# A language-model tower with routed experts on one core: who writes the empty rows, how rows are doubled, and how results are read back

**Trace summary.** One profiled execution on the slowest core, in us unless ns is written; L12 is line 12 of the kernel. 1 busy time (PEld: TensorE's weight loads), 2 busy tenths in 40 slices (PEclk: granted clock), 3 DMA queues, 4 the chain that ended last, 5 costly groups with the idle time before them and its releaser, 6 DMA issues.

```text
span 186.6 us, 3296 instructions
## 1 busy us (share of the span) xinstructions
PE 138.7 (74%) x838; PEld 95.9 (51%) x838; DVE 114.0 (61%) x433; ACT 77.4 (41%) x239; POOL 100.9 (54%) x131
## 2 busy tenths in 40 slices
PE   5179899989978799757988569989999999700000
PEld 2054334435535555437434239889999999600000
DVE  3926353264947967945678853877667776344734
ACT  1143012251283094082106236889988778400000
POOL 8900000202222678776847777777787877777600
PEclk9955999999999999995899957999999999975555
DMA  2377899700000101101100146345555611256743
GB/s 62 88 340 340 254 331 289 264 0 5 0 0 0 31 17 44 43 28 48 43 28 28 57 99 128 94 124 123 137 135 139 155 52 54 79 167 187 218 137 101
DMA packets 21136, 20.85 MB, mean 112 GB/s; under 512 B 3351, under 2 KB 18573, under 8 KB 20861
## 3 DMA queue, kind: packets, MB, share of 16 engines
q1 hardware_dynamic: 13648, 13.31, 25.1%
q0 software_dynamic: 2528, 5.20, 8.0%
q10 hardware_dynamic: 4940, 2.13, 4.4%
HBM read 11.21 MB, written 9.41 MB: 111 GB/s over the span
## 4 chain that ended last, share of the span: by engine, by line
PE 26%; POOL 15%; issue 8%; ACT 8%; DMA 6%; DVE 5%; ACTq 2%; POOLq 1%; SPq 1%; DVEq 0%
PE bank L1153 10%; PE bank L1143 9%; POOL slots L441 8%; ACT stage L522 5%; POOL results L454 4%; PE bank L1134 2%; DMA xt<-slots 2%; DMA results<-y_sb,dest 2%; ACTq L575 2%; DMA slots<-stage,slot_of 1%; ACT buf_a L504 1%; PE bank L977 1%; POOL rstd L422 1%; POOL rstd L432 1%; DMA buf_b<-results 1%
## 5 line engine op out<-in xcount | busy, mean ns | idle before, releaser
L454 POOL DMA_INDIRECT results<-y_sb,dest x47 | 46.4, 988 | 14.3 <-issue 9.4
L441 POOL DMA_INDIRECT slots<-stage,slot_of x32 | 31.9, 998 | 12.2 <-issue 9.6
L554 ACT ACTIVATE act_hT<-bank,tile_b 128x128 f32<-128x128 f32 x94 | 31.2, 404 | 8.2 <-PE bank L1143 7.8
L1153 PE MATMUL bank<-tile_w,act_hT 128*128 128x128 f32 x188 | 30.0, 283 | 0.2 <-ACT act_hT L554 0.2
L1143 PE MATMUL bank<-xtT,tile_w 128*128 128x128 f32 x188 | 29.8, 283 | 0.1
L1143 PEld LDWEIGHTS bank<-xtT,tile_w 128*128 128x128 f32 x188 | 25.7, 199 | 0.4 <-ACT xtT L544 0.4
L1153 PEld LDWEIGHTS bank<-tile_w,act_hT 128*128 128x128 f32 x188 | 25.1, 194 | 0.7 <-ACT act_hT L554 0.4
L896 PE MATMUL bank<-ident_b 128*128 128x512 bf16 x72 | 21.8, 451 | 1.9 <-POOL ident_b L388 1.9
L966 PE MATMUL bank<-x1T,convw_sb 128*128 128x512 f32 x48 | 22.2, 599 | 0.5 <-DVE x1T L649 0.5
L873 DVE TENSOR_TENSOR y_sb<-bank,fb_bc 128x128 f32<-128x128 f32 x47 | 13.7, 291 | 14.2 <-PE bank L1153 14.1
L862 DVE COPY tile_w<-w_sb 128x512 f32 x47 | 19.9, 425 | 3.9 <-issue 2.5
(11 more groups left out here) (205 smaller groups left out, 224.0 us busy)
## 6 DMA issues: line engine op xcount, KB each, us to landing
slots<-w_sb SPq DMA_DIRECT2D x1, 3096.0 KB, 8.8
xt<-slots SPq DMA_DIRECT2D x47, 64.5 KB, 2.4
w_sb<-in_L_ffn_W_dram SPq DMA_DIRECT2D x1, 2048.0 KB, 8.2
fb_bc<-in_L_ffn_b_dram SPq DMA_DIRECT2D x1, 1024.0 KB, 5.3
buf_a<-results ACTq DMA_DIRECT2D x16, 64.0 KB, 2.2
buf_b<-results ACTq DMA_DIRECT2D x16, 64.0 KB, 2.4
out_dram<-buf_c SPq DMA_DIRECT2D x16, 64.0 KB, 2.1
results<-y_sb,dest POOLq DMA_INDIRECT x47, 2.6
```

The lines of the kernel that those rows point to most:

```text
L441: pool.indirect_dma_start(out=slots, out_offset=bass.IndirectOffsetOnAxis(ap=slot_of[:, g, k, s:s + 1].bitcast(U32), axis=0), in_=stage[:, ...
L454: pool.indirect_dma_start(out=results, out_offset=bass.IndirectOffsetOnAxis(ap=dest[:, j:j + 1].bitcast(U32), axis=0), in_=y_sb[:, j % YB, ...
L554: last = act.activation(act_hT[:, b, c, :], bank[(2, 3, 5)[b]][:, c * P:(c + 1) * P], ACT.Gelu, bias=tile_b1[:, c, j:j + 1])
L1153: last = pe.matmul(bank[(4, 7)[j % 2]][:, 0:D], act_hT[:, b, c, :], tile_w[:, j % WB, HID + c * D:HID + (c + 1) * D], start=(c == 0), stop ...
```

**Timings so far.**

| what | value |
|---|---|
| time, median of 3 | 189.77 us (187.29 to 189.87) |
| the profiled execution: its own time, its span | 188.33 us, 186.6 us |
| TensorE (matmul) busy | 138.7 us (74%) |
| VectorE busy | 114.0 us (61%) |
| GpSimd busy | 100.9 us (54%) |
| ScalarE busy | 77.4 us (41%) |
| chain that ended last: TensorE, GpSimd, issue, ScalarE, transfers | 26%, 15%, 8%, 8%, 6% |
| mean granted TensorE clock | 0.88 |

**Task.**

```python
x = layer_norm(emb[ids] + pos, g1, b1)
y = conv1d(x, conv_w, padding=2) + conv_b              # 3 taps, 128 -> 256
a, g = split(y)
h = layer_norm((a * sigmoid(g))[:, :128] + x, g2, b2)
q, k, v = (layernorm(h) @ W >= threshold for W in (Wq, Wk, Wv))
h = h + (causal(q @ k.T) > 0.1) @ v                    # spiking attention
xf = layernorm(h).reshape(2048, 128)
w, idx = top_k(softmax(xf @ Wr + br), 2)               # 16 experts, 2 for each token
w = w / w.sum(-1)
out = h + xf + sum(w_k * (gelu(xf @ W1[e_k] + b1[e_k]) @ W2[e_k] + b2[e_k]) for k in (0, 1))
```

**Modification.** Three edits. ScalarE writes the zeros of the empty rows, as a copy of a zero column broadcast over the tile; GpSimd keeps the destination numbers. A normed row is written once by ScalarE from PSUM, and a second ScalarE instruction for each group copies the four rows in SBUF; the scatters of a group are put in the order of first experts, then second ones. At the end SyncE reads back the first experts' results and ScalarE the second ones', two sequences a transfer, each with its own semaphore.

```diff
@@ the table of stages
-            sc01=(54.1, 70.0, 84.6, 96.6),
-            sc10=(59.9, 74.7, 86.0, 98.0),
-            sc11=(61.1, 75.9, 89.7, 99.2),
-            sc20=(62.5, 77.3, 89.9, 100.6),
-            sc21=(63.7, 78.5, 91.1, 101.8),
-            sc30=(66.3, 80.9, 92.4, 103.2),
+            sc01=(62.5, 77.3, 89.9, 100.6),
+            sc10=(54.1, 70.0, 84.6, 96.6),
+            sc11=(63.7, 78.5, 91.1, 101.8),
+            sc20=(59.9, 74.7, 86.0, 98.0),
+            sc21=(66.3, 80.9, 92.4, 103.2),
+            sc30=(61.1, 75.9, 89.7, 99.2),
...
+            twin=(48.6, 61.8, 76.6, 91.6),
+            empty=(11.0, 11.0, 11.0, 11.0),
...
+        def read_back(engine, g, k, got):
+            await_results(engine, g)
+            for s in range(g * GS, (g + 1) * GS, 2):
+                row = k * T + s * P
+                engine.dma_start(gathered[k][:, s:s + 2, :],
+                                 results[row:row + 2 * P, :].rearrange("(s p) d -> p s d", p=P)).then_inc(got[s // 2], 16)
@@ SyncE
-            sp.wait_ge(empty_ready, 1)
+            sp.wait_ge(empty_ready, 2)
...
-            for s in range(SEQS):
-                sp.wait_ge(finished, s + 1)
-                sp.dma_start(out[s], final[:, s, :]).then_inc(stored, 16)
+            def store(g):
+                for s in range(g * GS, (g + 1) * GS):
+                    sp.wait_ge(finished, s + 1)
+                    sp.dma_start(out[s], final[:, s, :]).then_inc(stored, 16)
+
+            read_back(sp, 0, 0, got_first)
+            store(0)
+            read_back(sp, 1, 0, got_first)
+            read_back(sp, 2, 0, got_first)
+            store(1)
+            read_back(sp, 3, 0, got_first)
+            store(2)
+            store(3)
@@ GpSimd
-            link(pool.memset(empty_rows, 0.0))
...
-                pool.wait_ge(h1_normed, TOPK * (g * GS + s + 1))
+                if k == 0:
+                    pool.wait_ge(h1_normed, g * GS + s + 1)
+                else:
+                    pool.wait_ge(twin_ready, g + 1)
@@ ScalarE
+            def empty(g):
+                if g != 0:
+                    return
+                act.wait_ge(ident_ready, 2)
+                act.activation(empty_rows[:, :, 0:D], x1T[:, 0, 0, 0:1].unsqueeze(2).broadcast_to([P, PAGES, D]),
+                               ACT.Copy).then_inc(empty_ready, 1)
...
-                    for k in range(TOPK):
-                        act.activation(stage[:, k, g * GS + s, 0:D], blocks(bank[5], s), ACT.Identity,
-                                       scale=rstd[:, 2, g, s:s + 1],
-                                       bias=shift[:, 2, g, s:s + 1]).then_inc(h1_normed, 1)
+                    act.activation(stage[:, 0, g * GS + s, 0:D], blocks(bank[5], s), ACT.Identity,
+                                   scale=rstd[:, 2, g, s:s + 1],
+                                   bias=shift[:, 2, g, s:s + 1]).then_inc(h1_normed, 1)
+
+            def twin_rows(g):
+                seqs = slice(g * GS, (g + 1) * GS)
+                act.wait_ge(h1_normed, GS * (g + 1))
+                act.activation(stage[:, 1, seqs, 0:D], stage[:, 0, seqs, 0:D], ACT.Copy).then_inc(twin_ready, 1)
...
-            for s in range(SEQS):
-                if s % GS == 0 and (s == 0 or tiles_before(s // GS) > tiles_before(s // GS - 1)):
-                    await_results(act, s // GS)
-                for k in range(TOPK):
-                    row = k * T + s * P
-                    act.dma_start(gathered[k][:, s, :], results[row:row + P, :]).then_inc(got[s], 16)
+            for g in range(GROUPS):
+                read_back(act, g, 1, got_second)
@@ VectorE, finish(s)
-                dve.wait_ge(got[s], 16 * TOPK)
+                dve.wait_ge(got_first[s // 2], 16)
...
+                dve.wait_ge(got_second[s // 2], 16)
@@ TensorE, turn_h0(g)
-                    pe.wait_ge(h1_normed, TOPK * GS * g)
+                    pe.wait_ge(h1_normed, GS * g)
```

More of the change, by code:

```diff
@@ L214, in tower_kernel @@
             "logits_psum", "chosen_ready", "rank_psum", "slots_ready", "old_rows_out"))
+        twin_ready = sem("twin_ready")
         last_rows_out, full_ready, fulls_psum, perm_ready, list_psum, list_ready = map(sem, (
@@ L224, in tower_kernel @@
             "t_w", "t_dest", "t_xT_psum", "t_xT", "t_h_psum", "t_act", "t_y_psum", "t_y"))
-        got = [sem(f"got{s}") for s in range(SEQS)]
+        got_first = [sem(f"got_first{s}") for s in range(SEQS // 2)]
+        got_second = [sem(f"got_second{s}") for s in range(SEQS // 2)]
         finished, stored = sem("finished"), sem("stored")
@@ L530, in evacuate_list @@
                 act.activation(page_list[:], bank[3][0:1, 0:OLD_TILES], ACT.Copy).then_inc(list_ready, 1)
-            front(prologue=prologue, wturn=weights_out, list2=evacuate_list, tanh=gate_tanh, a=gate_a, n2=norm_z, h0T=evacuate_h0T,
+            front(prologue=prologue, wturn=weights_out, list2=evacuate_list, empty=empty, twin=twin_rows, tanh=gate_tanh, a=gate_a, n2=norm_z, h0T=evacuate_h0T,
                   tb2=evacuate_thr, rows=norm_h1)
@@ L563, in make_base @@
                     act.wait_ge(sd_ready, 1)
-                    act.wait_ge(h1_normed, TOPK * SEQS)
+                    act.wait_ge(h1_normed, SEQS)
                 act.activation(base[:, s, :], stage[:, 0, s, 0:D], ACT.Identity, scale=base_scale[:, 1, s:s + 1],
```

**Forecast.** GpSimd's nearly gapless scatter queue was taken to pass an earlier start on to the end. Opening 4.7, middle 1.95 and end 0.7 sum to 7.35 us off 189.77: 182.4 us, range 179.5 to 185.0.

**Outcome.** The kernel now needs 5.2% less time.

| | before | changed |
|---|---|---|
| time, median (lowest to highest) | 188.53 us (186.70 to 189.87) | 176.70 us (176.60 to 178.89) |
| ratio, 95% interval | | 0.948 (0.935 to 0.960) |
| profiled execution: own time, span | 188.33, 186.6 us | 176.71, 175.0 us |
| VectorE, GpSimd, ScalarE busy | 114.0, 100.9, 77.4 us | 108.8, 95.5, 79.4 us |
| mean granted TensorE clock | 0.880 | 0.906 |

The spans of the two profiled executions differ by 11.6 us. These are marks in the two traces; the last column is the gain that the stretch adds.

The account below looks back on a forecast made before the run.

Parts of the forecast that it names:

- Opening: Prologue: without GpSimd's clear, VectorE's subtraction costs some 0.3 us, not 5.03, and the prologue begins about 4.7 us earlier.
- ScalarE's clear at no cost: Prologue: ScalarE clears in a gap in which it idles 10.24 us before the first tanh, so zero on the path.
- Middle: ScalarE's row writes ahead of the scatters: 1.45 us once at the start of GpSimd's scatters, plus 0.5 for the last group.
- The 1.45: Start of GpSimd's scatters: four ScalarE writes of a group are left instead of eight taking 2.90 us; 1.45 us, counted once.
- I don't count all four groups, because GpSimd issues scatters nearly without a gap: GpSimd's scatter queue: the number of scatters stays, so an earlier start is passed on to the end and nothing shortens it.
- End: Read-backs of the last four sequences: two queues with two issues each land all by about 181.3 us; 0.7 us counted.

**Why the prediction was wrong: the mechanisms were there, and something was left out of each.**

**The main cause of the measured gain** (188.53 to 176.70 us) is that GpSimd's clear of 5.26 us no longer meets a VectorE subtraction in the prologue. With the clear alone put back on GpSimd at its old place the kernel took 184.75 us, 8.05 more than the changed kernel's 176.70. With the clear on GpSimd some 16 us later, where VectorE reads PSUM, it took 176.84 us. So neither GpSimd's time nor ScalarE's help is worth anything here; the meeting is. Two things go into the 8.05 us. The held subtraction keeps TensorE waiting, 4.2 us of idle time in the kernel before. And in both kernels with this hold TensorE ran at the lower of its two levels (1.2 and 2.4 GHz) behind it: its next 16 small matmuls took 1.87 us, against 1.05 us in the changed kernel. With the clear at its old place and 12 more filling matmuls (results unused), which kept TensorE busy while VectorE was held, the kernel took 179.28 us: 5.5 us came back though VectorE was held as long. So the clock has a part beside the wait. How large isn't settled, because the added matmuls were not tried without the hold, and there TensorE was at the lower level too in some executions.

The starts of the convolution show both, by single traces:

| | VectorE held | 16 small, 13 filling matmuls took (us) | convolution starts (us) |
|---|---|---|---|
| before | 5.0 us | 1.87, 5.15 | 23.02 |
| early clear on GpSimd | 5.1 us | 1.87, 5.52 | 23.39 |
| the same, TensorE kept at work | 5.1 us | 1.05, 2.97 | 19.19 |
| changed, one execution | no | 1.05, 4.44 | 17.26 |
| clear later, one execution | no | 1.87, 4.93 | 18.86 |
| read-back on one queue, one execution | no | 1.87, 4.65 | 18.50 |
| four more writes in group 2, one execution | no | 1.87, 4.80 | 18.59 |
| rows written twice, one execution | no | 1.09, 2.97 | 15.43 |

With the 13 filling matmuls at 2.97 us in both, the hold is worth 3.76 us (19.19 against 15.43); with the 16 small matmuls at 1.87 us in both, 4.5 to 4.9 us (23.39 against 18.86 and 18.50). In three of the five traces without the hold the stretch from the first transpose to the convolution took 13.24 to 13.60 us, as long as the 13.47 us of the kernel before. So the lower level is not the hold's doing alone, and the 1.47 us that this stretch gave between the two profiled executions are in part luck.

The Trainium skill, in SBUF — State Buffer, section "Who interferes with whom", says that GpSimd and a VectorE instruction in a two-port mode share a port pair, that whoever comes first has it for the whole instruction while the other waits in full, that `tensor_scalar` is such an instruction where its operands allow, that a VectorE instruction outside these modes with at most one input from SBUF does not contend, and that ScalarE waits on nobody. By that rule the subtraction, a `tensor_scalar` from SBUF, had to end with the clear, and three instructions that read PSUM had to pass: the traces agree (5.03 to 5.14 us against 0.29; and 1.39, 0.69 and 0.75 us beside the later clear, as without it). The skill's TensorE: Matmul & The Clock Gate, section "What's actually happening", has the lower level as the default, which activity releases; the clocks of 1.00 with the added matmuls and 0.64 without them agree.

**Opening: 4.7 us forecast, 5.76 between the two profiled executions, 8.05 by putting the clear back.** The step that failed is "the prologue and all that hangs on it begin about 4.7 us earlier": it took the gain as a shift of work of fixed length. For the hold itself the size was right: the first transpose moved by 4.29 us, and at the lower level the hold is worth 4.5 to 4.9 us. TensorE's clock was put at nothing. With the clear put back the convolution started 6.13 us later than in the changed kernel, and 1.33 us more went in a later stretch at a granted clock of 0.80; why the clock fell there isn't shown. ScalarE's clear at no cost was right: 5.31 us in a gap that still leaves 4.31 idle.

**Middle: 1.95 us forecast, 4.07 between the two profiled executions.** The forecast had 1.45 us ahead of the first scatter and 0.5 for the last group. The 1.45 held: counted from the convolution, the first scatter came 1.36 us earlier, and 1.37 us later again with rows written twice. The step that failed is "I don't count all four groups, because GpSimd issues scatters nearly without a gap". GpSimd did have gaps, 2.37 us before the last group's norm (0.76 in the changed kernel). The path there runs over ScalarE: group 2's eight writes, 2.79 us, stand right in front of the last group's first ScalarE instruction, so the four writes saved count a second time, 1.40 us, and TensorE's transposes behind them took 0.66 us and not 1.11. With four extra writes in group 2 alone the last group's norm came 1.21 us later against the first scatter, and with rows written twice in all groups 1.7 us later, where the forecast had 0.5. By time, writing rows twice again cost only 1.5 us (178.17 us), but its profiled execution began its convolution 1.83 us earlier than the changed kernel's, and behind that mark it was 3.0 us longer up to the first result scatter. So by the marks the middle is worth about 3 us; the times alone don't show more than the forecast had, and how much of the 4.07 us is the clock's isn't settled.

**End: 0.7 us forecast, 1.74 between the two profiled executions.** With the read-back on one queue again the kernel took 178.27 us, 1.6 more. The forecast counted the issues behind the last landing, and of the 1.74 us they have 0.84. It left out the landing itself, which has the other 0.90: 2.22 to 2.27 us in six traces with two queues, 3.14 and 2.77 us in the two with one. In the kernel before, ScalarE was still issuing the read-backs of the group before when the last scatter started (175.26 us), and likewise with one queue put back (166.39 us); with two queues they had all been issued by 160.4 us, well ahead of it (165.40). That these transfers delay each other is argued from this order, not tested alone.

**The starting point.** The forecast took its 7.35 us off 189.77 us, the median of three; with the fourth execution it is 188.53. So 1.24 of the 5.7 us between 182.4 and 176.70 us are not an error in the gain.

**What held.** The result scatters, 46.4 us busy and 14.3 of gaps before and after: what was won ahead of them was passed on, 9.83 us at the first and 9.86 at the last. The three parts put back one at a time cost 8.05, 1.5 and 1.6 us, together 11.1, beside the 11.8 between the medians and the 10.8 from the kernel before as measured with these kernels (187.5 us). By these times the opening is the largest error in the sum; between the two profiled executions it is the middle.

**What to carry to other kernels.**

When a small VectorE instruction ends together with a long GpSimd one that started before it, look at what meets what before moving work to another engine: placing the long instruction where VectorE reads PSUM was as good here. A wait ahead of TensorE can cost more than its idle time, so read the clock of the stretch after the wait too, and in several executions, since it can be low without the wait. And an engine that looks saturated by its busy rows still takes its start from others: before a saving is counted once, follow the chain of waits through every group.

**What the runs showed that I had not expected.**

- Twelve matmuls whose results nobody uses, put in front of the prologue, were worth 5.5 us where VectorE was held (184.75 to 179.28 us).
- TensorE's prologue does not always run at the same level, though its instructions are the same in these kernels. Without the hold, the same 13 filling matmuls took from 2.97 us (rows written twice) to 4.93 us (the later clear), and the convolution started between 15.43 and 18.86 us. The changed kernel's own runs lie at 176.6 to 176.7 us and once at 178.89; a difference of this size between two kernels needs several runs or a mark behind the prologue.
- The granted clock of a stretch can miss a low level at the very start of a trace. With the later clear the window from the first transpose to the convolution shows 1.00:

```profile
5.26:18.86 13.60, 12.11 (x49) 5.55 (x47) 5.23 (x12) 4.18 (x11) 0.00 (x0) 1.00 0.05 11
```

though its 16 small matmuls took 1.87 us, as at 0.50 in the kernel before, and TensorE was busy 12.11 us for nearly the same matmuls that took 8.34 us with the added fillings. Two more traces show the same (read-back on one queue, four more writes in group 2). Durations of matmuls of one shape are the surer reading there.
